# Graph propagation on a second, shorter list of edges, with index work placed under gathers

### What does this kernel compute?

```python
    def _L2_gnn_ref(x, edge_index):
        K = 10
        ALPHA = 0.1
        BETA = 0.9
        n = x.shape[0]
        row, col = (edge_index[0], edge_index[1])
        ones = jnp.ones(row.shape[0], dtype=x.dtype)
        deg = jax.ops.segment_sum(ones, row, num_segments=n)
        deg = jnp.maximum(deg, jnp.asarray(1.0, x.dtype))
        w = jax.lax.rsqrt(deg[row] * deg[col])
        h = x
        out = h
        for _ in range(K):
            msg = w[:, None] * out[col]
            out = jax.ops.segment_sum(msg, row, num_segments=n)
            out = out * BETA + h * ALPHA
        gamma = BETA ** K + ALPHA * sum((BETA ** i for i in range(K)))
        return out / jnp.asarray(gamma, x.dtype)
...
    x = _layernorm(x + _L2_gnn_ref(x, edge_index), axis=-1)
```

### Which lines change?

A second list holds those edges of the first whose target's segment has an edge of the first list; it has its own pairs, of 7 columns (`CB2`), and its own count `nbi2`. The first list is gathered once, from `G`; its sums are added into `G` and also stored to a new table `V1`, with the place from which the second list gathers. One pass from `V1` and six rounds from `UL` run over the second list, then its sums are added into `G` too. `T2` gets a further column, the place of the target's segment in the first list, computed in the stage before (`places`, `placed`). The building of the first list stands before and between the chunks of stage 8, that of the second behind the first two chunks of scatters. `V1` is cleared by nine more stores ahead of the first index load of stage 8, and the copies of ScalarE into `U` are gone.

```diff
-UW = D + 1
 T1W = D + 1
-T2W = D + 1
+T2W = D + 2
+VW = D + 1
 CB = 14
+CB2 = 7
+CW2 = CB2 * D
+NCB2 = J // CB2
+LAND = 512
 CW = CB * D
...
+                    def places():
+                        dve.wait_ge(emptied, NCH)
+                        ch.link(v.tensor_scalar(live, posd[:, :], float(EP), None, ALU.is_lt))
+                        ch.link(v.scalar_tensor_tensor(live, rho[:, :], 0.0, live, ALU.is_gt, ALU.mult))
+                        ch.link(v.tensor_tensor(live, live, fed[:, :], ALU.mult))
+                        ch.link(v.tensor_scalar(none_, live, -1.0, 1.0, ALU.mult, ALU.add))
+                        ch.link(v.tensor_tensor_scan(g_, none_, none_, 0.0, ALU.add, ALU.max))
+                        ch.link(v.tensor_tensor(x_, pos[:, :], g_, ALU.subtract))
+                        ch.tick(v.memset(y_[:, 0:1], 0.0))
+                        ch.link(v.scalar_tensor_tensor(x_, x_, 1.0, live, ALU.add, ALU.mult))
+                        ch.link(v.tensor_tensor(y_[:, 1:J], contS[:, 1:J], x_[:, 0:J - 1], ALU.mult))
+                        ch.link(v.tensor_tensor_scan(e_, contS[:, :], y_, 0.0, ALU.mult, ALU.max))
+                        ch.link(v.tensor_tensor(e0[:, 0:1], e_[:, J - 1:J], x_[:, J - 1:J], ALU.max))
+                        dve.sem_inc(cs[0], 1)
+                    def placed():
+                        carries_dve(ch, cs, 4, 1, ATS, pst, psb, ccol[:, :], ALU.mult, ALU.max, 0.0)
+                        ch.link(v.scalar_tensor_tensor(e_, FS[:, :], ccol[:, :], e_, ALU.mult, ALU.max))
+                        ch.link(v.tensor_tensor(x_, x_, e_, ALU.max))
+                        ch.link(v.tensor_scalar(y_, x_, 0.0, None, ALU.is_gt))
+                        ch.tick(v.tensor_copy(pair[:, 0:2 * J:2], rho[:, :]))
+                        ch.link(v.scalar_tensor_tensor(x_, x_, -float(EP + 1), y_, ALU.add, ALU.mult))
+                        ch.link(v.tensor_scalar(pair[:, 1:2 * J:2], x_, float(EP), None, ALU.add))
                     for c in range(NCH):
+                        if c == PLACED:
+                            places()
+                        if c == PLACED + 2:
+                            placed()
...
+        def ranks(ch, member):
             v = nc.vector
...
+            ch.link(v.tensor_scalar(none_, member, -1.0, 1.0, ALU.mult, ALU.add))
+            ch.link(v.tensor_tensor_scan(g_, none_, none_, 0.0, ALU.add, ALU.max))
...
+        def before_in_segment(ch):
+            v = nc.vector
+            ch.tick(v.memset(y_[:, 0:1], 0.0))
+            ch.link(v.tensor_tensor(y_[:, 1:J], contS[:, 1:J], x_[:, 0:J - 1], ALU.mult))
+            ch.link(v.tensor_tensor_scan(e_, contS[:, :], y_, 0.0, ALU.mult, ALU.max))
+            ch.link(v.tensor_tensor(t_[:, 0:1], e_[:, J - 1:J], x_[:, J - 1:J], ALU.max))
+        def after_in_segment(ch, member):
+            v = nc.vector
+            ch.tick(v.memset(b_[:, J - 1:J], 0.0))
...
+        def shift(ch, b, mask, moving):
+            s = 1 << b
+            for f in moving:
+                moved = nc.vector.copy_predicated(f[:, 0:J - s], mask[:, s:J], f[:, s:J])
+            ch.link(moved)
+        def distance(ch, b, mask):
+            v, s = nc.vector, 1 << b
+            ch.link(v.tensor_scalar(mask, d_, b, 1, ALU.logical_shift_right, ALU.bitwise_and))
+            ch.link(v.tensor_tensor(mv_, d_, mask, ALU.mult))
+            ch.link(v.tensor_tensor(d_, d_, mv_, ALU.subtract))
+            ch.tick(v.tensor_tensor(d_[:, 0:J - s], d_[:, 0:J - s], mv_[:, s:J], ALU.add))
+        def close_list(ch, f, index, back, inside):
+            v = nc.vector
+            ch.link(v.tensor_scalar(one_[:, :], pos[:, 0:1], mcol[:, :], None, ALU.add))
+            ch.link(v.tensor_scalar(inside, pos[:, :], one_[:, :], None, ALU.is_lt))
...
+        def count_pairs(ch, psk, width, into):
+            v, n = nc.vector, J // width
+            ch.link(v.tensor_reduce(small[:, 30:31], psk[:, :], AX, ALU.max))
+            ch.link(v.tensor_scalar(small[:, 0:n], pos[0:1, 0:J:width], small[:, 30:31], None, ALU.is_lt))
+            ch.link(v.tensor_reduce(small[:, 31:32], small[:, 0:n], AX, ALU.add))
+            ch.link(v.tensor_scalar(small[:, 31:32], small[:, 31:32], 2.0, None, ALU.max))
+            ch.link(v.tensor_copy(into[:, :], small[:, 31:32]))
...
+                    rows = V1[0:EP, :].rearrange("(p j) f -> p (j f)", p=P)
+                    for n in range(0, VW, 4):
+                        w = min(4, VW - n) * J
+                        sp.dma_start(rows[:, n * J:n * J + w], tab[:, 0:w]).then_inc(blanked, 16)
                     stage_indices(sp, taken, staged, (dstS,))
+                    sums = G[0:EP, :].rearrange("(p j) f -> p (j f)", p=P)
                     for c in range(NCH):
-                        q = c % 2
...
-                    with ch.loop(0, HALF, 12) as i:
-                        for q in range(2):
-                            c = i * 2 + q
...
+                    ranks(ch, core)
+                    before_in_segment(ch)
                     dve.sem_inc(cs[0], 1)
-                    carries_dve(ch, cs, 1, 1, ATS, pst, psb, ccol[:, :], ALU.mult, ALU.max, 0.0)
+                    carries_dve(ch, cs, 0, 1, ATS, pst, psb, ccol[:, :], ALU.mult, ALU.max, 0.0)
                     ch.link(v.scalar_tensor_tensor(e_, FS[:, :], ccol[:, :], e_, ALU.mult, ALU.max))
-                    ch.link(v.tensor_tensor(t_[:, 0:1], lp[:, 0:1], core[:, 0:1], ALU.max))
+                    after_in_segment(ch, core)
                     dve.sem_inc(cs[0], 1)
-                    carries_dve(ch, cs, 2, 1, ABS, pst, psb, ccol[:, :], ALU.mult, ALU.max, 0.0, backward=True)
+                    carries_dve(ch, cs, 1, 1, ABS, pst, psb, ccol[:, :], ALU.mult, ALU.max, 0.0, backward=True)
                     ch.link(v.scalar_tensor_tensor(lp, BS[:, :], ccol[:, :], lp, ALU.mult, ALU.max))
-
...
+                    ch.link(v.memset(sT[1][:, :], 0.0))
+                    def chunks(first, end):
+                        with ch.loop(first, end, 12) as i:
+                            for q in range(2):
+                                c = i * 2 + q
+                                k = i - first if first else i
+                                dve.wait_ge(got[q], k * (16 * C) + 16 * C * (first + 1))
+                                dve.sem_inc(loops, 1)
+                                row = rows3(slots[q][:, 0:C * T2W], T2W)
+                                v.tensor_copy(R1[:, bass.ds(c * C + IPS * J, C)], row[:, :, D + 1])
+                                ch.link(v.tensor_tensor(cols(wb, c), row[:, :, D], cols(rho, c), ALU.mult))
+                                ch.link(v.scalar_tensor_tensor(fj(sT[q][:, :]), row[:, :, 0:D], ALPHA, spread(cols(wb, c)), ALU.mult, ALU.mult))
+                                dve.sem_inc(taken, 1)
...
+                    chunks(0, 1)
+                    ch.link(v.tensor_scalar(mcol[:, :], g_[:, J - 1:J], -1.0, float(J), ALU.mult, ALU.add))
+                    dve.sem_inc(counted, 1)
+                    ch.tick(v.tensor_tensor(d_, g_, core, ALU.mult))
+                    dve.wait_ge(blanked, 16 * 25)
+                    ch.tick(v.tensor_copy(fields[0], posd[:, :]))
+                    ch.tick(v.tensor_scalar(fields[2], e_, 0.0, None, ALU.is_gt))
+                    ch.link(v.tensor_scalar(lp, lp, 0.0, None, ALU.is_le))
+                    ch.tick(v.scalar_tensor_tensor(t_, posd[:, :], -float(EP), live, ALU.add, ALU.mult))
+                    ch.link(v.scalar_tensor_tensor(fields[3], endpos[:, :], 1.0, lp, ALU.add, ALU.mult))
+                    ch.link(v.tensor_scalar(posl[:, :], t_, float(EP), None, ALU.add))
+                    for b in range(4):
+                        distance(ch, b, masks[b])
+                        shift(ch, b, masks[b], (fields[0], fields[2], fields[3]))
+                    chunks(1, 2)
+                    for b in range(4, STEPS):
+                        distance(ch, b, masks[b])
+                        shift(ch, b, masks[b], (fields[0], fields[2], fields[3]))
+                    close_list(ch, fields, iseg, iback, spot(INSIDE))
+                    dve.wait_ge(topped, 1)
+                    count_pairs(ch, psk, 2 * CB, nbi)
+                    chunks(2, HALF)
+                    dve.sem_inc(cs[0], 1)
+                    carries_dve(ch, cs, 2, D, ATS, pst, psb, carry[:, :], ALU.mult, ALU.add, 0.0)
                     for c in range(NCH):
                         s3 = R3[:, D + c * CD:D + (c + 1) * CD]
                         ch.link(v.tensor_tensor(rows3(frep[:, :]), spread(FS[:, c * C:(c + 1) * C]), repeat(carry[:, :], C), ALU.mult))
                         v.tensor_tensor(s3, s3, frep[:, :], ALU.add).then_inc(fixed, 1)
                         dve.wait_ge(fixed, c + 1)
...
-                    ch.link(v.tensor_scalar(wb[:, :], wb[:, :], BETA, None, ALU.mult))
-                    ch.link(v.tensor_scalar(mcol[:, :], g_[:, J - 1:J], -1.0, float(J), ALU.mult, ALU.add))
```

(255 more changed lines are left out.)

205 lines of the change are left out of this document (56 added, 149 removed).

### What did one profiled run look like?

How to read it: one execution, slowest core, us unless ns; L and a number is a source line. 1 busy time by engine, 2 the same in 40 slices (tenths; PEclk the granted TensorE clock), 3 DMA queues, 4 the chain that set the end, 5 groups by cost and what they waited for, 6 DMA issues and landing times. The chain is left out here.

```text
span 7491.1 us, 19020 instructions
## 1 busy us (share of the span) xinstructions
PE 991.6 (13%) x2150; PEld 456.0 (6%) x2150; DVE 3999.4 (53%) x4651; ACT 306.3 (4%) x555; POOL 4985.4 (67%) x4689
## 2 busy tenths in 40 slices
PE   0000000000001000000000000000000055655553
PEld 0000000000000000000000000000000022222221
DVE  8988719332322921152222222942222889999996
ACT  0000001000000100000000000000000000011110
POOL 6777770577776047736656657786777767777774
PEclk9999999855555555555555555555555578877876
DMA  4100000122221031122332333631001400000000
GB/s 139 26 12 16 16 12 25 48 65 47 65 47 26 25 120 13 13 76 18 18 24 18 18 17 46 163 66 10 10 9 32 136 15 15 18 17 18 18 15 11
DMA packets 228328, 281.45 MB, mean 38 GB/s; under 512 B 102204, under 2 KB 186798, under 8 KB 227870
## 3 DMA queue, kind: packets, MB, share of 16 engines
q0 software_dynamic: 159104, 74.86, 11.8%
q10 hardware_dynamic: 35136, 130.31, 5.0%
q1 hardware_dynamic: 34014, 75.62, 2.6%
HBM read 140.74 MB, written 141.90 MB: 38 GB/s over the span
## 5 line engine op out<-in xcount | busy, mean ns | idle before, releaser
L1423 POOL DMA_INDIRECT slot<-UL,islot x588 | 600.4, 1021 | 394.2 <-DMA islot<-dstS 207.0
L273 POOL DMA_INDIRECT slot<-T,islot x392 | 412.5, 1052 | 433.5 <-DMA islot<-dstS 309.4
L989 POOL DMA_INDIRECT R<-T,srcS x392 | 404.8, 1033 | 365.0 <-SPq L976 245.9
L1770 PE MATMUL psw<-w2g,HT 128*128 128x512 f32 x784 | 491.7, 785 | 425.0 <-DVE R L1955 425.0
L1681 POOL DMA_INDIRECT out_rows<-slot,sidxD x392 | 415.0, 1059 | 181.3 <-issue 140.2
L1703 POOL DMA_INDIRECT R<-T,srcD x392 | 420.9, 1074 | 168.1 <-issue 157.2
L292 POOL DMA_INDIRECT R<-G,srcD x392 | 444.3, 1133 | 127.2 <-issue 119.1
L303 POOL DMA_INDIRECT T<-slot,islot x392 | 411.9, 1051 | 145.5 <-issue 123.3
L292 POOL DMA_INDIRECT R<-in_x,srcD x392 | 417.4, 1065 | 130.4 <-issue 119.1
L292 POOL DMA_INDIRECT R<-in_x,dstD x392 | 421.2, 1075 | 119.4 <-issue 119.4
L1703 POOL DMA_INDIRECT R<-T,dstD x392 | 415.7, 1060 | 120.4 <-issue 120.4
(11 more groups left out here) (498 smaller groups left out, 4358.6 us busy)
## 6 DMA issues: line engine op xcount, KB each, us to landing
R<-T ACTq DMA_DIRECT2D x72, 528.0 KB, 3.7
T<-R ACTq DMA_DIRECT2D x60, 528.0 KB, 3.1
T<-R ACTq DMA_DIRECT2D x36, 512.0 KB, 3.8
T<-slot SPq DMA_DIRECT2D x28, 462.0 KB, 2.5
R<-in_x ACTq DMA_DIRECT2D x24, 512.0 KB, 3.3
R<-T ACTq DMA_DIRECT2D x24, 512.0 KB, 3.5
out_rows<-R ACTq DMA_DIRECT2D x24, 512.0 KB, 3.1
UL<-R SPq DMA_DIRECT2D x42, 224.0 KB, 1.9
```

The lines of the kernel that those rows point to most:

```text
L273: pool.indirect_dma_start(slots[q][:, o:o + width], None, t, bass.IndirectOffsetOnAxis(ap=islots[q][:, n * C + j:n * C + j + 1], axis=0), ...
L989: pool.indirect_dma_start(into[c % 3][:, j * T1W:(j + 1) * T1W], None, T1, bass.IndirectOffsetOnAxis(ap=index[:, e:e + 1], axis=0), bounds ...
L1423: pool.indirect_dma_start(slots[q][:, j * width:(j + 1) * width], None, table, bass.IndirectOffsetOnAxis(ap=islots[q][:, j:j + 1], axis=0) ...
L1770: full = nc.tensor.matmul(psw[:, g * 512:(g + 1) * 512], HT[q][:, t * P:(t + 1) * P], w2g[:, g * 896:g * 896 + 512], start=True, stop=True)
```

### How fast was the old version?

| | |
|---|---|
| time, median of 3 | 7494.46 us (7491.73 to 7497.74) |
| profiled execution, its own time | 7493.04 us |
| its span | 7491.1 us |
| GpSimd (POOL) busy | 4985.4 us, 67% |
| VectorE (DVE) busy | 3999.4 us, 53% |
| TensorE (PE) busy | 991.6 us, 13% |
| gathers from `UL` (L1423, x588) | 600.4 us busy, 394.2 idle before them |

### What happened to the run time?

Change in run time: -5.2%.

The kernel after the change takes 7103.61 us (median of 8, 7096.73 to 7105.84) against 7495.9 us (median of 8, 7491.73 to 7502.93): a ratio of 0.9475 (95% interval 0.9464 to 0.9485).

What follows compares the result with a forecast made beforehand. GpSimd's issue of indirect transfers was taken to set the pace, with a serial VectorE tail between passes. Savings of 363 and 52 us less losses of 18 and 8 gave net 389: 7110 us, range 7070 to 7260.

Steps and rivals of the forecast that it cites:

- The saving of the list stages: From first gather of the list to first gather of stage 11: 923 us against 1286, 363 saved.
- the second write-back: List stages: adding the second list's sums into `G` was put at 85 us.
- The size of the second list, three pairs of 7 columns: Second list: fullest partition estimated at about 42 edges for random edges, just three pairs of 7, so 42 gathers.
- One more pair: Second list: a fullest partition of 43 or more needs four pairs, 56 gathers, about 7250 us; much likelier than six pairs.
- Six pairs: Second list: one full partition keeps 84 gathers a round in narrower chunks, about 7590 us; slower overall given 0.02.
- A round of 81 us: Each of six rounds over the second list: 55 us of gathers and 26 of tail; six rounds, 480.
- The scatters of the first list and the building of the second, 142 us: List stages: 84 scatters, 164 us before, partly stalled by the building, last landings overlapping the next gathers: 142.
- The first pass over the second list, 90 us: List stages: the pass from `V1`, with its landing behind the scatters, was put at 90 us.
- The pass over the first list: List stages: the first list's one gather pass was put at 126 us up to its scatter.
- Index work moved under gathers, 52 us saved: Between stage 8's last summed chunk and the list's first gather: 96 us, 44 without the index work; 52 saved.
- The nine new clears, 18 us lost: Start of stage 8: nine more blank stores, 6.5 MB, ahead of the first index load cost 18 us.
- The work on places, 8 us lost: Stage before stage 8: computing the places was put at 8 us lost.

### Why was the prediction right?

The kernel took 7103.61 us where 7110 were forecast, with the range 7070 to 7260. The saving of the list stages was forecast as 363 us and was 364.8. The agreement is closer than the terms are, and that is luck: in the list stages one term was 18.4 us too low, two others 12.5 and 12.6 too high, and two more 2.3 and 2.5 too low.

**The main cause: fewer columns in every round. Shown.** Each round issues one gather for each column of the list, 1.30 us apart. The second list has 42 columns where the first has 84, so six rounds of 77.9 us stand in place of seven of 140.6. When the second list was padded to the 84 columns, with nothing else changed, the kernel took 7725.2 us, slower than the 7504.25 of the kernel before in the same series; with one pair (14 columns) added it took 7303.95. With 84 columns whose padding did not share a row it took 7581.02 (before in the same series: 7491.33), and a round 135.1: with the columns put back, the narrower chunks and the moved index work together do not pay for the extra pass and the second write-back. The gain of the list stages comes with the columns. (Each of the three is a single execution, but the differences are 89 us and more.)

**The size of the second list, three pairs of 7 columns. Right.** The trace has 252 gathers in six rounds, 42 each. That the fullest partition holds about 42 entries was an estimate for random edges, and it lay on the very edge of three pairs; the count shows only that it holds at most 42 and more than 28. One more pair was named as the likely way to miss, at about 7250 us; with four pairs forced the kernel took 7304, outside the range. Six pairs were put at about 7590; forced, they took 7725.2 with the shared padding row and 7581.02 with rows of their own.

**A round of 81 us. It was 77.9.** The sum took 480 us for six rounds, though six times 81 is 486; they took 467.4. 42 gathers are 54.7 us and the tail is 23 instead of the 26 that were allowed. The waits for staged indices inside a round, for which the 26 allowed, do not appear with 42 columns: of the seven waits (141.0 us) six are the ends of passes, 22.7 to 23.9 us each, and the seventh is 0.3.

**The scatters of the first list and the building of the second, 142 us. This step failed: it was 160.4.** The sum started from the 164 us between the first scatter and the first gather of stage 11 before, and ended 22 lower, although it counted a stall by the building, because the last landings would overlap the next gathers. But GpSimd waited only 8.1 us at the end of that stretch, so at most that could go; the rest is issue. It was issuing these accumulating scatters nearly to the end of the stretch, as the rows by line show for the kernel before and the kernel after (shortest, median, longest in ns; first and last start).

```profile
L1450 POOL DMA_INDIRECT G<-slot,islot x84: 1553/1553/1747, 4471.5 to 4626.0; - x84
```

```profile
L1517 POOL DMA_INDIRECT G<-slot,islot x84: 1553/1554/1900, 3459.0 to 3617.5; - x84
```

Before, 84 scatters took 154.5 us from the first start to the last, 1.86 us each, and after the change 158.5. The building of the second list on VectorE (3459.6 to 3509.8 us) ran under the first 28 of them, and GpSimd never waited for it. It shows only in the scatters beside it, many of which took 1.6 to 1.9 us where most of the later ones took 1.55; over all 84 the mean rose from 1557 to 1604 ns, which is the 4 us of difference. So the stall that the forecast expected did not come, either.

**The first pass over the second list, 90 us. It was 77.5**, as long as any round: the forecast had its gathers land behind the scatters, and they did not. This and the 12.6 us of the rounds made up for the miss above. The pass over the first list took 128.3 us (126 forecast) and the second write-back 87.5 (85).

**Index work moved under gathers, 52 us saved. It was 55.7**, from the last gather of stage 8 to the first of the list (104.8 to 49.1). With the moves, the closing and the count of the first list put back behind the fixes the gap grew to 86.4 us and the kernel took 7146.98 us: 37.3 of the 55.7 are shown by a run. The other 18.4 are read from the traces. The ranks and the flags of the segments, which stood between the last sums and the first fix, are gone from there (15.5 us became 1.8), and one moved field fewer saves 5.0. The stores of the sums chunk by chunk, the other change to this tail, shorten nothing by themselves, as they are in that run too; whether the short gap could do without them was not tried.

**The nine new clears, 18 us lost. It was 17**: from the store of `X` to the first gather 48.0 us (2661.3 to 2709.35) became 65.2 (2676.4 to 2741.6). The rate of the older clears from which the forecast started, 12.8 MB in 44 us, would have given 22, and it does not say how it came to 18. The start of the stretch in the kernel before:

```profile
2661.33 0.33 SPq L1253 DMA_DIRECT2D X<-R  x1
```

With the clears issued behind the first two index loads it was 48.9 and the kernel took 7091.57. It is a wait in the queue of SyncE, where the index load stands behind the clears of `V1`. These are 6.6 MB (eight stores of 784 KB and one of 196 KB) at about 410 GB/s, which makes 16 us, as the DMA view of the kernel after shows from 2676 to 2760 us, in 40 slices:

```profile
GB/s 382 382 382 382 382 693 454 119 406 418 397 418 394 421 397 418 406 406 400 415 403 406 406 406 406 412 415 400 415 403 193 0 17 16 9 17 8 17 16 9
```

The two index loads of 14 KB were issued at 2723.3 us and took 17.6 us to land. The trace agrees with the Trainium skill's page "DMA: Bandwidth & Descriptors", section "Queues, rings and completion order": on each DMA engine the descriptors of such a queue are consumed in the order of the ring.

**The work on places, 8 us lost. It was about 10.6.** The store of `X`, ahead of stage 8, came 15.1 us later; 4.5 of that were there already at the last gather before the new work (2403.4 instead of 2398.9), in code that the change does not touch. The gathers of stage 8 themselves took 4.4 us longer (535.5 to 540.0), which was not forecast. It is in the gathers and not between them: their mean rose from 1052 to 1063 ns, over 392 of them. With the moves, the closing and the count put back behind the fixes the pass was 2.6 us shorter, and the rest was not tried.

**What the sum left out: the shared zero row.** All padding entries gather one row. In the last chunk of a round, which holds the most padding, a gather lands 5.9 us after its issue; with a row for each partition it is 2.4, the round falls to 73.2 us and the kernel to 7070.99 us (ratio to before 0.944, 0.9424 to 0.9456; the list stages are 32.1 us shorter). The kernel before had it as well: the last gathers of its first round from `UL` (3582 to 3600 us) landed 7.7 us after their issue, the first (3488 to 3506 us) 2.8. So the forecast tail, read from its rows, held it without naming it. It is also, as the two runs with 84 columns show, why padding costs more than its issue: three pairs of padding cost 622 us with the shared row (612.6 in the list stages) and 510 with rows of their own (7581.02 - 7070.99; 511.3 in the list stages), near the 506 that the gathers, fixes and scatters alone were expected to cost.

### What carries over to other kernels?

Where a pass costs one indirect transfer per column, count the columns each round really needs: work whose answer is already final should leave the list, and the price of a list is that of its fullest partition. Put index work that needs none of the gathered data under the gathers of the pass before, and issue bulk stores behind the small loads that the next stage waits for. Give padding entries different rows.

### What was not expected of the hardware?

- A gather of 128 rows, many of them the same row, is issued as fast as any other (997 to 1000 ns) but lands late: median 5.4 us with 84 columns, of which at least half are padding on one row, and 2.4 us when each partition reads its own. The time is in the packets of the DMA engines: in the last chunk of a round 176 packets held the 16 engines for 81.8% of 9 us, and with separate rows 224 packets for 7.5% of 9.5 us. What inside a packet's path is slow was not tried.
- An accumulating scatter keeps GpSimd for 1.55 us where a gather keeps it for 1.00, so a write-back of 84 columns (158.5 us) costs more than a round of gathers (109).
- Bulk stores beside gathers make them land late without making their pass longer. With 6.6 MB of clears landing beside the first twelve gathers of stage 8, these landed 6.6 us after their issue instead of 2.4, and the pass took 539.9 us against 540.0: the landings overlap, and GpSimd went on issuing every 1.30 us. That they get in each other's way agrees with the Trainium skill's page "DMA: Bandwidth & Descriptors", section "Issuing engines are not separate DMA queues", by which both run on the same 16 DMA engines.
